# Another order of the work at the end of layer 1 in a two-layer graph network, and no memset between the gathers of the last 125 targets

**Profile.** How to read it: one execution, slowest core, us unless ns; L and a number is a source line. 1 busy time by engine, 2 the same in 40 slices (tenths; PEclk the granted TensorE clock), 3 DMA queues, 4 the chain that set the end, 5 groups by cost and what they waited for, 6 DMA issues and landing times.

```text
span 968.7 us, 15177 instructions
## 1 busy us (share of the span) xinstructions
PE 844.4 (87%) x5144; PEld 676.7 (70%) x5144; DVE 636.7 (66%) x1329; ACT 418.2 (43%) x811; POOL 648.5 (67%) x975
## 2 busy tenths in 40 slices
PE   6955796678989989888979999999988999999795
PEld 5845585556768887667768888899875666665573
DVE  6353677676677669867787777766865355656853
ACT  5522445444455546545445555554543211211241
POOL 4598988888888888888888888888870011111000
PEclk9955658885676669988889999999999999999798
DMA  9355134444354445565555555555544455555110
GB/s 204 68 125 160 57 58 107 129 115 128 78 141 108 112 141 152 152 152 147 137 138 128 144 138 139 141 154 143 147 96 114 125 155 148 174 158 175 63 31 20
DMA packets 60240, 121.14 MB, mean 125 GB/s; under 512 B 16767, under 2 KB 37070, under 8 KB 57033
## 3 DMA queue, kind: packets, MB, share of 16 engines
q1 hardware_dynamic: 40734, 95.92, 31.7%
q0 software_dynamic: 18368, 24.13, 15.8%
q10 hardware_dynamic: 1056, 0.07, 0.1%
HBM read 83.27 MB, written 36.68 MB: 124 GB/s over the span
## 4 chain that ended last, share of the span: by engine, by line
POOL 52%; PE 28%; issue 8%; DVE 8%; DMA 2%; SPq 1%; ACT 1%; DVEq 0%; ACTq 0%; POOLq 0%
POOL shared L849 25%; POOL cnt_rows L854 14%; POOL zs_third L849 12%; PE bank L2310 6%; PE bank L2340 5%; PE bank L2142 3%; PE bank L2309 3%; PE bank L2341 2%; PE bank L2195 2%; DVE zus L1126 2%; PE bank L2050 2%; PE bank L1953 1%; DMA zs_third<-zu_table,src_col 1%; PE bank L2337 1%; DMA own_table<-own_out 1%
## 5 line engine op out<-in xcount | busy, mean ns | idle before, releaser
L849 POOL DMA_INDIRECT shared<-zu_table,src_col x306 | 297.7, 973 | 51.7 <-issue 49.2
L854 POOL MEMSET cnt_rows<- 54x300 f32 x450 | 165.7, 368 | 0.3
L849 POOL DMA_INDIRECT zs_third<-zu_table,src_col x144 | 140.4, 975 | 23.2 <-issue 23.2
L2050 PEld LDWEIGHTS bank<-zus,shared 125*128 125x128 f32 x900 | 128.4, 231 | 16.1 <-issue 12.4
L2050 PE MATMUL bank<-zus,shared 125*128 125x64 f32 x900 | 130.7, 316 | 6.7 <-ACT shared L1761 2.9
L1126 DVE TENSOR_TENSOR setup<-iota_b,bank 128x500 bf16<-128x500 bf16 (+1 forms) x224 | 124.6, 609 | 9.9 <-PE bank L2267 9.8
L2195 PE MATMUL bank<-layer,oh 128*125 128x84 f32 x900 | 124.9, 308 | 0.8 <-DVE layer L1212 0.8
L2195 PEld LDWEIGHTS bank<-layer,oh 128*125 128x125 f32 x900 | 122.3, 223 | 1.1 <-issue 1.1
L1759 ACT ACTIVATE shared<-shared,node_id 125x2304 f32<-125x2304 int32 x25 | 55.4, 2216 | 96.6 <-DMA shared<-in_edges 50.8
L1816 ACT ACTIVATE setup<-bank 125x500 bf16<-125x500 f32 (+1 forms) x91 | 57.0, 680 | 60.3 <-PE bank L2267 59.4
L1114 DVE SCALAR_TENSOR_TENSOR oh<-iota_w,win_first,bank 128x2250 f32<-128x2250 f32 x24 | 61.3, 2553 | 20.4 <-ACT bank L1770 18.2
(11 more groups left out here) (264 smaller groups left out, 1656.2 us busy)
## 6 DMA issues: line engine op xcount, KB each, us to landing
shared<-in_edges SPq DMA_DIRECT2D x25, 1125.0 KB
own_table<-own_out SPq DMA_DIRECT2D x25, 375.0 KB
counts_table<-setup SPq DMA_DIRECT2D x13, 683.6 KB
shared<-own_table SPq DMA_DIRECT2D x14, 448.0 KB
counts_table<-cnt_rows SPq DMA_DIRECT2D x9, 683.6 KB
spare<-counts_table SPq DMA_DIRECT2D x13, 382.8 KB
shared<-zu_table,src_col POOLq DMA_INDIRECT x306, 3.9
zs_third<-own_table SPq DMA_DIRECT2D x7, 448.0 KB
```

The lines of the kernel that those rows point to most:

```text
L849: nc.gpsimd.indirect_dma_start(out=zs[t % 3][:, j * KR:(j + 1) * KR], out_offset=None, in_=zu_table, in_offset=bass.IndirectOffsetOnAxis(a ...
L854: nc.gpsimd.memset(idle[t >= FIRST], 0.0).then_inc(idle_set, 1)
L2050: last = mm(ps(c, 128, (j - a) * KR, (j - a + 1) * KR), ohT[:, j * 128:(j + 1) * 128], zus[0:W, t, :], start=True, stop=True)
```

**Timings so far.**

- time, median of 3 runs: 972.12 us (969.04 to 973.23)
- profiled execution, its own time: 970.65 us
- span of that execution: 968.7 us
- mean granted TensorE clock: 0.863 of full speed
- TensorE matmul busy: 844.4 us (87%)
- TensorE weight load busy: 676.7 us (70%)
- VectorE busy: 636.7 us (66%)
- ScalarE busy: 418.2 us (43%)
- GpSimd busy: 648.5 us (67%)
- GpSimd gathers, 450: 438.1 us
- GpSimd memsets between them, 450: 165.7 us

**Task.**

```python
def _L0_gnn_ref(Z, U, Dmat, head_w, edge_index):      # attention over 4 heads of 16
    src, dst = (edge_index[0], edge_index[1])
    ZU = jnp.einsum('nd,kdr->knr', Z, U)
    zs = ZU[:, src, :]
    zd = ZU[:, dst, :]
    logits = (zs * zd).sum(-1) / scale
    seg_max = jax.vmap(lambda l: jax.ops.segment_max(l, dst, num_segments=N))(logits)
    exp_l = jnp.exp(logits - seg_max[:, dst])
    seg_sum = jax.vmap(lambda e: jax.ops.segment_sum(e, dst, num_segments=N))(exp_l)
    alpha = exp_l / (seg_sum[:, dst] + 1e-16)
    agg = jax.vmap(lambda w_: jax.ops.segment_sum(w_, dst, num_segments=N))(alpha[..., None] * zs)
    ...
def _L1_gnn_ref(h, relvectors, w_ih, w_hh, b_ih, b_hh, edge_src, edge_dst, edge_rel):
    msg = h[edge_src] + relvectors[edge_rel]
    red = jax.ops.segment_sum(msg, edge_dst, num_segments=h.shape[0])
    return _gru_cell(red, h, w_ih, w_hh, b_ih, b_hh)
h = jnp.maximum(_layernorm(x, axis=-1), 0.0)
x = x + _L0_gnn_ref(h, ...)
h = jnp.maximum(_layernorm(x, axis=-1), 0.0)
x = x + _L1_gnn_ref(h, ...)
```

**Modification.** GpSimd no longer runs a memset behind each gather of window 24, nor waits for it. In window 22 (t == AHEAD) TensorE's matmuls of `keep_clock` stand ahead of count group 5 instead of between groups 5 and 6. In window 23 VectorE makes the second and third chunk of the logits of window 24 ahead of the wait for the sums of window 23, and the scans, maxima, differences and weighing of window 24 stand between the steps of window 23. ScalarE and TensorE follow this order: the exponentials of window 24 move into window 23's part, and the blocks of layer 2 (`sum_blocks(0, ...)`) that stood between TensorE's steps stand behind the sums of window 24.

```diff
--- before.py
+++ after.py
@@ -850,8 +850,9 @@
                             out=zs[t % 3][:, j * KR:(j + 1) * KR], out_offset=None, in_=zu_table,
                             in_offset=bass.IndirectOffsetOnAxis(ap=src_col[:, t, j:j + 1], axis=0),
                         ).then_inc(g_zs[t % 3][c], 16)
-                        pool.wait_ge(idle_set, t * C + j + 1)
-                        nc.gpsimd.memset(idle[t >= FIRST], 0.0).then_inc(idle_set, 1)
+                        if t < NW - 1:
+                            pool.wait_ge(idle_set, t * C + j + 1)
+                            nc.gpsimd.memset(idle[t >= FIRST], 0.0).then_inc(idle_set, 1)
 
             def windowed():
                 pool.wait_ge(st_zu, 16 * 2 * 5)
@@ -1259,25 +1260,25 @@
                 one_hots(t + 1, 1 - h)
                 logits(t + 1, t // 2 + h, 1 - h, 0)
                 shift(t - 1)
+                logits(t + 1, t // 2 + h, 1 - h, 1)
+                logits(t + 1, t // 2 + h, 1 - h, 2)
+                remainder(t - 1, 1 - h)
+                rest_of_rows(t - 1)
                 dve.wait_ge(agg_made, t + 1)
                 weigh(t, edge_sums(t))
-                remainder(t - 1, 1 - h)
+                scan(t + 1, 1 - h)
                 keep_means(t)
+                find_most(t + 1)
                 relation_one_hots(t + 1)
-                rest_of_rows(t - 1)
+                differ(t + 1)
                 renew(t)
+                weigh_rows(t + 1, 1 - h)
                 shift(t)
-                logits(t + 1, t // 2 + h, 1 - h, 1)
                 remainder(t, h)
-                logits(t + 1, t // 2 + h, 1 - h, 2)
-                scan(t + 1, 1 - h)
-                find_most(t + 1)
                 rest_of_rows(t)
 
             def attend_last(t, h):
 
-                differ(t)
-                weigh_rows(t, h)
                 dve.wait_ge(agg_made, t + 1)
                 weigh(t, edge_sums(t))
                 keep_means(t)
@@ -1666,18 +1667,18 @@
                 scale_rows(t - 1)
                 normalise_rows(t - 1, 1 - h)
                 first_of_rows(t - 1)
+                second_of_rows(t - 1)
                 own_transposed(t - 1)
-                second_of_rows(t - 1)
                 pack_counts(t)
                 keep_turned(t + 1)
+                exponentials(t + 1)
                 scale_rows(t)
                 normalise_rows(t, h)
                 first_of_rows(t)
+                keep_own_gates(t - 1)
                 second_of_rows(t)
-                keep_own_gates(t - 1)
 
             def attend_last(t, h):
-                exponentials(t)
                 own_transposed(t - 1)
                 pack_counts(t)
                 scale_rows(t)
@@ -2100,11 +2101,10 @@
                 begin_sum(t - 2, early_blocks(t - 2), LARGEST)
                 if t in AGAIN:
                     begin_sum_again(t)
-                if counts:
-                    count_ahead(t - 1, 5)
                 if t == AHEAD:
                     keep_clock(7)
                 if counts:
+                    count_ahead(t - 1, 5)
                     count_ahead(t - 1, 6)
 
             def keep_clock(blocks):
@@ -2149,24 +2149,19 @@
                 dense_part(t, t - 1)
                 target_rows(t + 1)
                 sum_rows(t, t % 2)
+                turn_logits(t + 1)
                 turn_own(t - 1)
-                sum_blocks(0, 0, 2)
                 turn_means(t)
-                sum_blocks(0, 2, 3)
                 add_means(t)
+                turn_most(t + 1)
                 pe.wait_ge(part_kept, len(PARTS))
                 turn_row(t + 1)
-                sum_blocks(0, 3, 4)
                 pe.wait_ge(x1_made, 2 * t + 1)
                 all_own_products(t - 1)
-                sum_blocks(0, 4, 9)
-                turn_logits(t + 1)
-                sum_blocks(0, 9, 13)
-                turn_most(t + 1)
-                sum_blocks(0, 13, 18)
 
             def attend_last(t):
                 sum_rows(t, t % 2)
+                sum_blocks(0, 0, 18)
                 pe.wait_ge(own_kept, 2 * t - 2)
                 pe.wait_ge(hTw_kept, 3)
                 dense_part(t, 0)
```

**Predicted.** No engine is full; the bound is a chain through in-order TensorE, stalling on VectorE and the last gathers. Terms -2.3 and -1.0, with 0.3 us for a steadier clock, gave -3.6 us: 968.5 us, range 965.0 to 972.4.

**After the run.** The edit hardly moved the run time (-0.35%).

| | before | after |
|---|---|---|
| time, median of 42 runs each | 971.66 us (967.83 to 981.2) | 968.98 us (961.35 to 974.62) |
| ratio, after to before | | 0.9965, 95% interval 0.9951 to 0.9979 |
| profiled execution, its own time | 970.65 us | 965.52 us |
| span of that execution | 968.7 us | 963.7 us |
| granted TensorE clock, mean | 0.863 | 0.871 |

The gain is small but clear of zero: 2.7 us between the medians, 3.4 us by the ratio (0.0035 x 971.66). The two profiled executions differ by 5.1 us, because that of after is one of its faster ones; what the traces show of a stage must not be added up as if it were the gain of the median.

What follows compares the result with a forecast made beforehand.

Steps and rivals of the forecast that it cites:

- Clock-keeping: TensorE, before count group 5: filler moved into the 2.33 us idle gap instead of running 3.82 us behind it; about -2.3 us.
- Gathers: GpSimd, window 24: 18 gathers without memsets finish about 4 us earlier, landing near 723.3; zero gain, but condition of the first term.
- Order: End of layer 1: last window's scans and weights come ahead of renewing the previous window's rows; -2.5 and +1.5, net -1.0 us.
- The give-back: TensorE: the four blocks now filling the gap, 737.54 to 739.01, move behind the last sums and give 1.5 us back.
- The sum: Whole kernel: -2.3 - 1.0, with 0.3 us for a steadier clock, makes -3.6 us, 968.5 us.
- a gain ahead of layer 2 survives it: TensorE is busy throughout the first 40 us of layer 2, so a gain ahead of it should survive.
- The way to a slower kernel: Gathers without memsets take 1.5 us each, VectorE waits for the last landing, TensorE loses clock: about 974 us; slower 0.06.

**Why the prediction was right, and where a term was off.**

The forecast was 968.5 us, 3.6 us below the 972.12 known then (3 runs); measured were 968.98, 2.7 us below the 971.66 of 42 runs and 3.4 by the ratio of 0.9965. The same kernel, measured again, came 4.4 us below before (967.19 and 971.56 us, ratio 0.9952). The main cause: TensorE's clock-keeping matmuls now fill a gap in which it waited for VectorE, instead of standing behind it. Moved alone, with nothing else changed, they bring the kernel to 0.9963 of before (0.9934 to 0.9992), which is as much as the whole change brings within the intervals. The second cause is the new order together with the missing memsets: without the move of the clock-keeping matmuls these two measured 0.9972 (0.9947 to 0.9998). The missing memsets in the old order, with nothing else changed, were not run. By the times alone either one is about as good as both; that the first is the larger rests on the traces, where the first copy of layer 2 came 3.8 us earlier with it, 2.4 with the second and 5.5 with both.

Point by point:

- Clock-keeping, forecast -2.3 us. The mechanism was right, the size too small. The forecast took the matmuls' 3.82 us as fixed and gained only the idle time. But behind 2.33 us of idling they ran in a stretch granted 0.72 of the clock; inside the gap it was 1.00 and they took 2.42 us. The sums of window 23 start 3.15 us earlier, and with this change alone the first copy of layer 2 came 3.8 us earlier, 0.6 us of it because the row products behind had the full clock in that trace. Inside the gap one matmul followed another in 108 ns; behind it the first were some 208 ns apart and only the last ones 108. The Trainium skill (TensorE: Matmul & The Clock Gate, section "Wait — 56ns, not 53.3ns?") puts matmuls back to back at their columns over 1.2 GHz at the lower level, and over 2.4 GHz and some 2.5 ns more at the upper. The trace agrees: for 250 columns that is an estimate of 107 ns at the upper level and 208 at the lower.
- Gathers, forecast zero, but as a condition: a pitch of 1.25 us, a landing near 723.3. Measured were 1.25 us, the last issue at 717.24 instead of 720.81; the last gather landed at 723.0 instead of 727.0, and the last chunk was taken up at 723.16 without a wait. But the forecast made it a condition of the clock-keeping term, and it is one of the new order: with memsets in all windows and the old order the moved matmuls gained all the same (ratio 0.9963), while the new order alone, with memsets in all windows, made VectorE wait 3.29 us for the last landing (727.72) and gained nothing (1.0004, 0.998 to 1.0027). That kernel without the memsets of window 24 took 967.61 instead of 971.97 us in runs side by side.
- Order, forecast -1.0 us net, of -2.5 and +1.5. With the clock-keeping matmuls where they were, order and missing memsets brought the last sums 3.6 us nearer (29.8 instead of 33.4 us behind VectorE's second scan of window 23), and the first copy of layer 2 came 2.4 us nearer (49.6 instead of 52.0): -3.6 and +1.2. The give-back was right. Too small was the gain: before, the last sums started 12.2 us behind the end of the sums of window 23, and the forecast had them start 9 to 10 us behind it, where the row products end. It was 8.6 us here, as in the first trace of the kernel after, and in others 6.9 with the row products at the full clock and 9.9 at 0.60 of it.
- The sum. The terms measured in the traces give more than the forecast, 5.5 us between the two first traces, yet the medians give 2.7 and, measured again, 4.4. That the total came so near the forecast is in part luck: both terms were larger than forecast, and less than their sum arrived in the times. Why the rest did not arrive is open. The possible limit that was tried is the landing of the last gather, at 723.0, 720.0 and 723.6 us in three traces without memsets in window 24, where an execution that comes earlier must wait. With the memsets of window 23 dropped too, one reached the last chunk at 721.60, and the median was 2.0 us below the kernel after beside it; the two ratios, 0.9944 and 0.9952, are too close to call that shown. Beside it there is scatter in the clock that comes with either kernel: the row products ran at granted clocks between 0.60 and 1.00 in the new order (3 us at the last sums between the slowest and the fastest trace), and layer 2, from its first copy to the end, took either 208.6 to 208.8 or 210.3 to 210.4 us. In one and the same stretch of 5 us the three shorter traces had a clock of 1.00 and the five longer ones 0.66, one trace of the kernel after in each group. What decides which clock is granted there was not found; the idle time just ahead of it does not decide alone, as it was 3.31 us in traces of both groups.
- That a gain ahead of layer 2 survives it: right. From its first copy to the copy of window 20, layer 2 took 144.05 to 144.08 us in all eight traces of the two kernels and their variants.
- The way to a slower kernel, gathers at 1.5 us each, did not happen: in the trace of the kernel after only one of the 18 had that pitch (710.74 to 712.25 us).

**What to carry to other kernels.**

Work that only keeps the clock up belongs inside the idle gap, in front of the instruction that is waited for: the same 21 matmuls took 3.8 us of TensorE's time behind the gap, and 2.4 us within it that would have been idle. When work of the next block is pulled ahead of a wait on an in-order engine, its inputs must be there by then; here that took a last gather issued 3.6 us earlier, and without it the new order was worth nothing. A stage that wins 5 us in one pair of traces can be worth 3 in the median, so a stage is compared by distances from a common mark, in more than one trace, and its worth is taken from the medians.

**What the runs showed of the hardware.**

- The pitch of gathers on GpSimd was 1.475 us with a memset of 54 x 300 elements between them and 1.25 us without (0.95 + 0.36 + 0.16 against 0.95 + 0.30): a memset of 0.36 us costs only 0.22, as the gap ahead of the next gather shrinks from 0.30 to 0.16.
- In the kernel with the new order alone the last gather landed 5.5 us behind its issue: issued at 722.22, taken up at 727.72 by VectorE, which had waited for it. In the eight traces this last gather took 3.5 to 6.2 us (5.8 and 3.5 in the two of the kernel after), and over all gathers of the kernel after it is 2.4 to 7.9 us, median 3.8. The Trainium skill (DMA: Bandwidth & Descriptors, section "Anatomy of one DMA — SWDGE (gpsimd) path") has a fixed cost of about 2.0 us and the bytes' time, which for 32 KB is an estimate of 2.1 us; the fastest gathers here (2.4 us) come near it, the one that VectorE waited for took more than twice that, and the measurement decides.
- The kernel after with the same 1.7 us of idling in the stretch from 725 to 730 us (TensorE busy 3.27 and 3.28 of 5 us) was granted 0.69 of the clock in the next 5 us in one execution and 1.00 in another; the last sums came 1.7 us apart for it.
- Layer 2 repeated itself within 0.03 us over its first 20 windows in all eight traces; one step behind them took 15.6 or 17.3 us, at a granted clock of 1.00 or 0.66.
